# Attention scores from 64-row matmuls in the two row halves of TensorE, in place of stacked 128-row ones

## What was changed

The stacked tiles and the DMAs that fill them are gone. `a_q_halves` and `a_k_halves` get a ring of two over the pairs. The scores of both heads of a unit are now six matmuls of 64 rows: head 0 reads partitions 0 to 63 and head 1 partitions 64 to 127, alternating, for the three products high x high, high x low and low x high; before, the two matmuls of a head gave all four products, low x low too. The first unit of a pair waits on the semaphore that VectorE raises when k's low part is written. ScalarE no longer waits for earlier stacking before it writes a high part.

```diff
--- before.py
+++ after.py
@@ -812,7 +812,6 @@
     INNER = HEADS * DH
     SCALE = float(DH) ** -0.5
     S_RING, P_RING = 2, 4
-    STACKS = 16 * 8
 
     with ExitStack() as cx:
         def sb(name, shape, dt=F32):
@@ -838,9 +837,7 @@
 
         x_sb = ahead.tokens[:].rearrange("p s j d -> p (s j d)")[:, 0:KC * N].rearrange("p (k n) -> p k n", k=KC)
         v_sb = sb("a_v", [P, 2, NB, 2 * P])
-        nat = {m: sb(f"a_{m}_halves", [P, 2, N], F32R) for m in "qk"}
-        q_st = sb("a_q_stack", [P, 2, 2, N], F32R)
-        k_st = sb("a_k_stack", [P, 2, 2, 2, N], F32R)
+        halves = {m: sb(f"a_{m}_halves", [P, 2, 2, N], F32R) for m in "qk"}
         probs = sb("a_probs", [P, P_RING, 2, N])
         o_hi = sb("a_o_hi", [P, 4, N], F32R)
         o_lo = sb("a_o_lo", [P, 4, N], F32R)
@@ -867,7 +864,6 @@
         pj_done = sem("a_pj_done")
         pj_evac = sem("a_pj_evac")
         hi_done = sem("a_hi_done")
-        stacked = [sem("a_stacked0"), sem("a_stacked1")]
         s_done = sem("a_s_done")
         max_done = sem("a_max_done")
         masked = sem("a_masked")
@@ -935,6 +931,12 @@
             if not known(b):
                 return b * UNITS + (u + uses_before(1, 0) - UNITS)
             return len(AHEAD) + len([n for n in range(b * UNITS + u) if has_piece(*divmod(n, UNITS))])
+
+        def keys_use(b, p):
+            u = NB * (p - 2) + 3
+            if known(b) and b * UNITS + u < 0:
+                return (2, 6)[p]
+            return uses_before(b, u) + 1
 
         def highs_before(b, u):
 
@@ -975,11 +977,13 @@
                 if not (known(b) and b * UNITS + u < S_RING):
                     pe.wait_ge(exp_done, b * UNITS + (u - S_RING + 1))
                 if qb == 0:
-                    pe.wait_ge(stacked[p % 2], b * (STACKS * PAIRS // 2) + STACKS * (p // 2 + 1))
-                for h in range(2):
-                    lhsT = q_st[:, p % 2, h, qb * P:(qb + 1) * P]
-                    nc.tensor.matmul(s_ps[:, u % S_RING, h, :], lhsT, k_st[:, p % 2, h, 0, :], start=True, stop=False)
-                    last = nc.tensor.matmul(s_ps[:, u % S_RING, h, :], lhsT, k_st[:, p % 2, h, 1, :], start=False, stop=True)
+                    pe.wait_ge(pj_evac, keys_use(b, p))
+                passes = ((0, 0), (0, 1), (1, 0))
+                for n, (of_q, of_k) in enumerate(passes):
+                    for h in range(2):
+                        head = slice(h * DH, (h + 1) * DH)
+                        last = nc.tensor.matmul(s_ps[:, u % S_RING, h, :], halves["q"][head, p % 2, of_q, qb * P:(qb + 1) * P],
+                                                halves["k"][head, p % 2, of_k, :], start=n == 0, stop=n == len(passes) - 1)
                 last.then_inc(s_done, 1)
 
             def turn(b, u):
@@ -1060,7 +1064,7 @@
                 kind, which, part = piece
                 if kind not in "qk":
                     return
-                hi, lo = nat[kind][:, 0, :], nat[kind][:, 1, :]
+                hi, lo = halves[kind][:, which % 2, 0, :], halves[kind][:, which % 2, 1, :]
                 dve.wait_ge(hi_done, highs + 1)
                 if kind == "q":
                     nc.vector.scalar_tensor_tensor(out=lo, in0=pj_ps[:], scalar=SCALE, in1=hi.bitcast(F32),
@@ -1156,7 +1160,7 @@
                     act.wait_ge(pj_done, pj)
                 nc.scalar.copy(x_hi[:], x_sb[:]).then_inc(xhi_done, 1)
 
-            def high(piece, used, stack_before, b):
+            def high(piece, used, b):
 
                 kind, which, half = piece
                 act.wait_ge(pj_done, used + 1)
@@ -1169,9 +1173,7 @@
                         act.wait_ge(ot_done, b * PAIRS + 2 * which)
                     nc.scalar.copy(v_sb[:, which % 2, 2 * half:2 * half + 2, :], two_tiles).then_inc(pj_evac, 1)
                 else:
-                    if stack_before is not None:
-                        act.wait_ge(*stack_before)
-                    nc.scalar.activation(nat[kind][:, 0, :], pj_ps[:], ACT.Copy, scale=SCALE if kind == "q" else 1.0)\
+                    nc.scalar.activation(halves[kind][:, which % 2, 0, :], pj_ps[:], ACT.Copy, scale=SCALE if kind == "q" else 1.0)\
                         .then_inc(hi_done, 1)
 
             def exps(b, u):
@@ -1207,7 +1209,7 @@
             for n, piece in enumerate(AHEAD):
                 if n in (0, 3):
                     weights_high(2 if n == 0 else 3)
-                high(piece, n, (stacked[0], STACKS) if piece[1] == 1 and piece[0] in "qk" else None, None)
+                high(piece, n, None)
                 if n == FIRST_SCORES:
                     exps(0, 0)
             exps(0, 1)
@@ -1220,8 +1222,7 @@
                     if has_unit(b, u - 1):
                         turned(b, u - 1)
                     if has_piece(b, u):
-                        high(piece_at(u), uses_before(b, u),
-                             (stacked[(p + 1) % 2], b * (STACKS * PAIRS // 2) + STACKS * ((p + 1) // 2 + 1)), b)
+                        high(piece_at(u), uses_before(b, u), b)
                     if has_unit(b, u + S_RING):
                         exps(b, u + S_RING)
                     if qb == 2 and has_pair(b, p - 1):
@@ -1307,43 +1308,10 @@
             def one(t, b):
                 return t[b] if isinstance(b, int) else t[bass.ds(b, 1)].rearrange("o p j d -> (o p) j d")
 
-            def raw(t):
-                return t.bitcast(F32)
-
-            HALF = (slice(0, DH), slice(DH, P))
-
-            def stack_q(par):
-
-                for h in range(2):
-                    for part in range(2):
-                        sp.dma_start(raw(q_st[HALF[part], par, h, :]), raw(nat["q"][HALF[h], part, :])).then_inc(stacked[par], 16)
-
-            def stack_k(par):
-
-                for h in range(2):
-                    for to in range(2):
-                        sp.dma_start(raw(k_st[HALF[to], par, h]), raw(nat["k"][HALF[h]])).then_inc(stacked[par], 16)
-
-            for par in range(2):
-                sp.wait_ge(pj_evac, (1, 5)[par])
-                stack_q(par)
-                sp.wait_ge(pj_evac, (2, 6)[par])
-                stack_k(par)
-
             def batch(b, steps):
                 if has_unit(b, UNITS):
                     sp.wait_ge(x_split, b + 1)
                     sp.dma_start(x_sb[:], one(env.xnT_dram, b + 1)).then_inc(x_in, 16)
-                for u in range(2, steps, NB):
-                    p = u // NB
-                    if not has_piece(b, u):
-                        continue
-                    sp.wait_ge(s_done, b * UNITS + NB * (p + 1))
-                    sp.sem_inc(turnstile, 1)
-                    sp.wait_ge(pj_evac, uses_before(b, u) + 1)
-                    stack_q(p % 2)
-                    sp.wait_ge(pj_evac, uses_before(b, u) + 2)
-                    stack_k(p % 2)
 
             over_batches(sp, batch)
 
```

## The program it belongs to

```python
q = (x @ Wq).reshape(B, N, H, Dh).transpose(0, 2, 1, 3)      # B=16, N=512, D=256, H=16, Dh=64
s = jnp.einsum('bhid,bhjd->bhij', q * scale, k)
gm = jax.lax.stop_gradient(jnp.max(s, axis=-1, keepdims=True))   # over the whole row
p = jnp.where(causal_mask, 0.0, jnp.exp(s - gm))
num = jnp.einsum('bhij,bhjd->bhid', p, v)
out = num / (jnp.sum(p, axis=-1, keepdims=True) + EPS)
...
x = x + _L0_attn_ref(xn, ...) + _L0_ffn_ref(xn, ...)
```

## The kernel as it stood

| | before |
|---|---|
| median of 3 runs, us | 3047.97 (3047.25 to 3051.15) |
| span of the profiled execution, us | 3044.2 |
| TensorE busy, share of the span | 93% |
| VectorE busy | 68% |
| ScalarE busy | 55% |
| q0 and q1 DMA packets, share of 16 engines | 4.3% and 36.3% |
| bytes moved by DMA, MB | 301.87 |

### Profiler output for the unedited kernel

How to read it: one execution, slowest core, us unless ns; L and a number is a source line. 1 busy time by engine, 2 the same in 40 slices (tenths; PEclk the granted TensorE clock), 3 DMA queues, 4 the chain that set the end, 5 groups by cost and what they waited for, 6 DMA issues and landing times. The chain is left out here.

```text
span 3044.2 us, 52504 instructions
## 1 busy us (share of the span) xinstructions
PE 2825.1 (93%) x17305; PEld 2318.3 (76%) x17305; DVE 2072.7 (68%) x4604; ACT 1682.7 (55%) x3921; POOL 550.5 (18%) x456
## 2 busy tenths in 40 slices
PE   6999999969999999999999999999999999789998
PEld 5888888856777777777777777777777777589997
DVE  6555555457877777787877777777777787554442
ACT  3444444336666666666666666666666666554442
POOL 3211122020102021010110111202101021223332
PEclk9999999989999999999999999999999999999999
DMA  4212222044544445454454454545445444443431
GB/s 158 69 69 76 71 79 71 29 109 99 114 103 111 111 110 118 108 112 108 109 114 107 110 113 103 116 111 110 111 103 114 108 110 109 103 117 72 111 71 20
DMA packets 162830, 301.87 MB, mean 99 GB/s; under 512 B 31279, under 2 KB 86848, under 8 KB 162702
## 3 DMA queue, kind: packets, MB, share of 16 engines
q1 hardware_dynamic: 141422, 281.62, 36.3%
q0 software_dynamic: 21280, 18.89, 4.3%
HBM read 60.23 MB, written 39.06 MB: 33 GB/s over the span
## 5 line engine op out<-in xcount | busy, mean ns | idle before, releaser
L1074 DVE TENSOR_REDUCE a_nmax<-a_s_ps 128x2 f32<-128x1024 f32 x512 | 623.0, 1217 | 220.8 <-PE a_s_ps L982 201.6
L1182 ACT ACTIVATE a_probs<-a_s_ps,a_nmax 128x128 f32<-128x128 f32 (+3 forms) x1024 | 529.6, 525 | 163.0 <-DVE a_s_ps L1082 150.9
L981 PE MATMUL a_s_ps<-a_k_stack,a_q_stack 128*128 128x512 f32 x1024 | 430.4, 420 | 135.6 <-DMA a_k_stack<-a_k_halves 103.6
L1097 DVE TENSOR_SCALAR a_probs<-a_probs,a_rden 128x128 f32<-128x128 f32 (+3 forms) x1024 | 407.4, 440 | 9.2
L982 PE MATMUL a_s_ps<-a_k_stack,a_q_stack 128*128 128x512 f32 x1024 | 404.8, 395 | 0.0
L981 PEld LDWEIGHTS a_s_ps<-a_k_stack,a_q_stack 128*128 128x128 f32 x1024 | 193.7, 189 | 268.2 <-DMA a_k_stack<-a_k_halves 103.5
L1269 POOL TENSOR_TENSOR a_ao<-a_ao,a_part 128x512 f32<-128x512 f32 x96 | 127.5, 1328 | 1333.9 <-ACT a_part L1166 1333.9
L992 PE MATMUL a_pt_ps<-ident,a_probs 128*128 128x128 f32 x2560 | 364.5, 273 | 3.0 <-ACT a_pT L1192 2.9
L992 PEld LDWEIGHTS a_pt_ps<-ident,a_probs 128*128 128x128 f32 x2560 | 311.3, 141 | 73.5 <-issue 4.7
L1192 ACT COPY a_pT<-a_pt_ps 128x256 f32<-128x256 f32 (+3 forms) x256 | 177.4, 693 | 201.8 <-PE a_pt_ps L992 201.8
L960 PE MATMUL a_pj_ps<-a_x_hi,a_w_hi 128*128 128x512 f32 x512 | 226.9, 443 | 14.6 <-DVE a_x_lo L1056 10.2
(11 more groups left out here) (163 smaller groups left out, 6730.5 us busy)
## 6 DMA issues: line engine op xcount, KB each, us to landing
a_k_stack<-a_k_halves SPq DMA_DIRECT2D x512, 256.0 KB
a_q_stack<-a_q_halves SPq DMA_DIRECT2D x512, 128.0 KB
pT<-in_L_ffn_W SPq DMA_DIRECT2D x14, 1024.0 KB, 6.5
n_x<-in_L_attn_x SPq DMA_DIRECT2D x16, 512.0 KB, 6.4
n_base<-in_L_attn_x SPq DMA_DIRECT2D x16, 512.0 KB, 4.3
xnT_dram<-n_xnT SPq DMA_DIRECT2D x16, 512.0 KB, 5.5
h_dram<-n_h SPq DMA_DIRECT2D x16, 512.0 KB, 5.1
out<-n_base SPq DMA_DIRECT2D x16, 512.0 KB, 2.9
```

Of the source, the lines that this page charges most:

```text
L981: nc.tensor.matmul(s_ps[:, u % S_RING, h, :], lhsT, k_st[:, p % 2, h, 0, :], start=True, stop=False)
L1074: nc.vector.tensor_reduce(nmax[:, u % P_RING, :], s_ps[:, u % S_RING], AX_X, ALU.max, negate=True)\
L1097: last = nc.vector.tensor_scalar(pr, pr, rden[:, u % P_RING, h:h + 1], None, ALU.mult)
L1182: last = nc.scalar.activation(probs[:, u % P_RING, h, 0:n], s_ps[:, u % S_RING, h, 0:n], ACT.Exp, bias=nmax[:, u % P_RING, h:h + 1], accum ...
```

## A guess before measuring

TensorE was taken to pace attention, busy 374 of 400 us. The terms, -103.6 for the stacked k, -15 for the matmuls and +15 for the exponential's wait, gave about -104 us: 2944 us, range 2870 to 3040.

## Timing with the edit

Faster: a run takes 4.4% less time than it did.

The changed kernel takes 2912.05 us (2911.65 to 2914.3, four runs) against 3047.84 us before in the same comparison. The ratio is 0.9555, with a 95% interval of 0.9541 to 0.9568: 136 us faster.

What follows compares the result with a forecast made beforehand.

Steps and rivals of the forecast that it cites:

- the main term: First score matmul of a pair: its 103.6 us of waiting for the copy of the k halves was expected to go nearly whole.
- The wait for the stacked k, 103.6 us, goes nearly whole.: Before a pair's first score matmul: k's low half is met about three units earlier in TensorE's order, removing nearly all 103.6 us.
- The wait for an exponential grows by 15 us.: TensorE's 31.7 us of waits, at 16 places, before score matmuls: stays and may grow some 15 us, as a unit shortens.
- Row halves run side by side.: Score matmuls: six half-height ones overlap as the values' column halves do, so a unit costs three slots, 0.72 us.
- the way to the other side: Score matmuls: row halves run one after the other, 1.57 us a unit, 328 us over 512 units, about 3270 us; slower: 0.14.
- A unit's scores cost 0.87 to 0.92 us with the changes between whole and divided array, 0.06 to 0.01 less than before.: Score matmuls: 0.72 us of slots plus 0.15 to 0.2 us of array changes a unit, against 0.93 us before.
- the matmuls' term: Score matmuls over 512 units: a gain of 5 to 30 us from half-height matmuls, 15 taken.

## Looking back

### Why the prediction was right

The forecast was 2944 us, within 2870 to 3040, and faster; the kernel takes 2912 us. The main cause was named and has now been shown: the DMAs that stacked q and k, and no longer exist, held TensorE up. With the scores computed over all 128 rows as before, and only the stacking left out, the kernel took 2907.5 us, 141 us less than before; the 64-row matmuls therefore contributed nothing. With the same DMAs put back the changed kernel took 2943.6 us without waiting for them and 3024.7 us with the wait. That the total came within 32 us is in part luck: beside the main term, what the forecast missed on the waits for exponentials and on the clock, some 48 us, was partly offset by 22 us that it missed on the matmuls.

- **The wait for the stacked k, 103.6 us, goes nearly whole.** Right: no wait for a DMA or for k's low half is left before the scores.
- **The wait for an exponential grows by 15 us.** Wrong in sign. The idle time before scores for other reasons than the stacks fell from 32.0 to 8.1 us. It sat mostly at the turns of the batch loop, 13 of its 16 places and 28 of its 32 us, because VectorE's next instructions arrived late: 35.1 us of VectorE's waits there before, 15.2 us after, and 34.8 us with the stacking DMAs put back and unread. The instruction packet at such a turn started 1.6 to 2.2 us behind VectorE's maxima among the copies of k, and 0.5 to 0.8 us behind them without copies. The wait was read as one of the exponentials' own pace, which a shorter unit would tighten; the waits of VectorE at the same moments would have shown otherwise. The Trainium skill says, in "Runtime: NRT & Kernel Launch", section "Instruction fetch mechanics", that an engine fetches instructions by DMA and that a taken branch to a page it doesn't hold makes it wait for that; the traces fit this, and add that with data in flight the wait is longer, 2.98 instead of 1.10 us at one turn.
- **Row halves run side by side.** Right: 0.90 us for six matmuls against 1.59 us with both heads in one row half, where the kernel took 3254.8 us. That also prices the way to the other side, the two halves one after the other: about 3270 us was forecast for it.
- **A unit's scores cost 0.87 to 0.92 us with the changes between whole and divided array, 0.06 to 0.01 less than before.** Mis-sized. The three slots of 0.23 us are right, and save four slots, 0.93 us, a pair. But the changes take about 0.98 us a pair more than before, where 0.6 to 0.8 was taken: the transposes come 0.90 us behind the start of six matmuls, scores behind a projection start 0.08 us later, and each group of transposes behind scores takes 0.057 us longer. Together a pair takes 11.98 us of matmuls instead of 11.93 with all rows: a loss of 7 us, where a gain of 15 was taken. The Trainium skill's "TensorEngine Tiling (Array Packing)", section "Tiling Modes", says that a change of tiling mode drains TensorE; the 0.32 us instead of 0.23 from a projection's last matmul to the scores agrees.
- **Not in the sum: the clock.** Behind some of the waits of 1.8 us and more TensorE's granted clock fell to 1.2 GHz, six times between 700 and 2500 us before and never after: about 9 us.

The account of the spans, 133.4 us apart: 127.5 us of waits before scores and 9 us of clock, less 7 us of matmuls, make about 130; some 4 us stay unassigned. The step that failed most is the 15 us of growth in the exponential's wait, 39 us from what happened (it fell by 24); the matmuls' term was off by 22 us the other way.

### What to carry to other kernels

When the pacing engine waits for on-chip copies, try to read the data where it lies before reshaping the matmuls: here that alone was the gain, and splitting the array about broke even, because going into the divided array and out again cost about the one slot of 0.23 us that half-height matmuls side by side saved in a unit. A wait that recurs once a loop turn should be followed back through the engines to its first cause, and heavy DMA traffic at the turn is a candidate for it. What a step is worth depends on what else limits the loop: row halves in place of whole rows came out 24 us faster while the DMAs set the pace, and gained nothing once they were gone.

### What the runs showed of the hardware

- Matmuls in different row halves overlapped even when the program has three of one half ahead of three of the other (2913.44 us against 2912.05 us interleaved). The Trainium skill's "TensorE: Matmul & The Clock Gate", section "Part 3: Packing small matmuls — row/col tiling", says that matmuls start and end strictly in program order. By that, three in the one half and then three in the other would have to start one after another for the most part, and the trace has them start in pairs. Either the rule doesn't hold here, or something between the program and the engine changes the order; no run parts the two.
- Going from column halves (the values matmuls) to row halves cost no more than going from column halves to the whole array: the scores start 0.80 us after the second half of the values both in the changed kernel (1204.08 and 1204.88 us) and in the one whose scores use all rows.
- With 1.6 MB moved in the 8 us around a turn of the loop, the 8 KB packet of instructions came 1.6 us later than with idle DMA engines. TensorE idled 1.5 to 2.2 us at each of the 13 turns with the DMAs, and 0.2 to 0.6 us without them; behind seven of the 13 its clock then fell to half.
